# Four-block transformer kernel: batch-wise statistics behind the residuals, projection weights in the second bit check, bias addition ahead of a wait

### Which function is being tuned?

```
x = x + attention0(layernorm(x), ctx)   # 12 heads of 64, 64 keys per batch, layernorms on x, ctx, q and k
x = x + ffn0(layernorm(x))              # ternary weights: silu(x w1) * (x w2), gelu(. h1), gelu(. h2), . w3
x = x + attention1(layernorm(x), ctx)   # 16 heads of 16, masked keys
x = x + moe(layernorm(x))               # 8 experts, each row goes to one of them
```

### Which lines change?

- `tile_moments(order, b)` is new: four BN_STATS, one wait, four BN_AGGR, one wait, for the four tiles of a batch. It has none of the no-operation instructions that `moments` has.
- Attention 0: residual no longer takes statistics. new_stats(b) waits for the four residuals of batch b, calls tile_moments and one add_eps over four columns, and counts a_var up by four. It stands behind query_var(b + 1) in turns 1 and 2; the statistics of batches 2 and 3 both stand behind the last residual.
- The bit checks: fw3 leaves the first check and enters the second. The tail of the first check is broken up between the last residuals, and its take_bits comes before residual(LAST, 2).
- POOL: add_bias(b) stands before keep(b - 1).
- Attention 1: batches 0, 1 and 2 take their statistics together behind their fourth residual; batch 3 keeps them tile by tile.

```diff
+        def tile_moments(order, b):
+            for t in range(b * TT, (b + 1) * TT):
+                order.mark(nc.vector.bn_stats(stats[:, t, 0:6], x_res[:, t, :]))
+            order.join()
+            for t in range(b * TT, (b + 1) * TT):
+                order.mark(nc.vector.bn_aggr(mean_var[:, t, :], stats[:, t, 0:6]))
+            order.join()
...
+                add_bias(b)
                 if b:
                     keep(b - 1)
-                add_bias(b)
...
-                dve.wait_ge(a_o_taken, n + 1)
-                moments(order, n, [x_tile])
-                add_eps(n).then_inc(a_var, 1)
+
+            def new_stats(b):
+                dve.wait_ge(a_o_taken, TT * (b + 1))
+                tile_moments(order, b)
+                add_eps(b * TT, TT).then_inc(a_var, TT)
...
-            steps = bit_steps(Order(dve, f_check_own[0]), 0, (fh1, fw1, fw2, fw3))
+            steps = bit_steps(Order(dve, f_check_own[0]), 0, (fh1, fw1, fw2))
...
                 query_var(b + 1)
+                new_stats(b - 1)
                 if b == 1:
                     dve.wait_ge(ld_ffn, 64)
                 next(steps, None)
...
             residual(LAST, 0)
+            for _ in range(2):
+                next(steps, None)
+            residual(LAST, 1)
             for _ in steps:
                 pass
-            for j in range(1, TT):
-                residual(LAST, j)
-                if j == TT - 2:
-                    take_bits(dve, 0, 0)
-
+            take_bits(dve, 0, 0)
+            residual(LAST, 2)
+            residual(LAST, 3)
+            new_stats(LAST - 1)
+            new_stats(LAST)
...
-                two_products(first, [ps[:, ring_bank(4 * KH + j), 0:D] for j in range(2)], fw3, f_ha,
+                two_products(second, [ps[:, ring_bank(4 * KH + j), 0:D] for j in range(2)], fw3, f_ha,
...
-                        for _ in bit_steps(Order(dve, f_check_own[1]), 1, (fh2,)):
+                        for _ in bit_steps(Order(dve, f_check_own[1]), 1, (fh2, fw3)):
...
-                dve.wait_ge(c_wo_taken, n + 1)
-                moments(r_order, n, [x_tile])
-                add_eps(n).then_inc(c_var, 1)
+                if b == LAST:
+                    dve.wait_ge(c_wo_taken, n + 1)
+                    moments(r_order, n, [x_tile])
+                    add_eps(n).then_inc(c_var, 1)
+                elif j == TT - 1:
+                    dve.wait_ge(c_wo_taken, n + 1)
+                    tile_moments(r_order, b)
+                    add_eps(b * TT, TT).then_inc(c_var, TT)
```

More of the change, by code:

```diff
@@ L1185, in ffn_tensor @@
                     ring_free(pe, i, 4 * KH + j)
-                    product(first, ps[:, ring_bank(4 * KH + j), 0:D], fw3, f_ha, slice(0, D), tokens[j],
+                    product(second, ps[:, ring_bank(4 * KH + j), 0:D], fw3, f_ha, slice(0, D), tokens[j],
                             f_mm_full, swap=True)
```

### Where does the old version spend its time?

The page is one execution under the profiler, slowest core; times in us unless marked ns, Lnnn a source line. Parts: engine busy times, 40 slices in busy tenths (PEclk is TensorE's granted clock), DMA queues, the critical chain, the costliest instruction groups (busy, mean ns, idle before and its releaser), DMA issues.

```text
span 848.2 us, 11381 instructions
## 1 busy us (share of the span) xinstructions
PE 773.4 (91%) x4207; PEld 628.8 (74%) x4207; DVE 450.9 (53%) x866; ACT 254.8 (30%) x502; POOL 188.1 (22%) x180
## 2 busy tenths in 40 slices
PE   5999999978989999999999999979777599999996
PEld 4665666667778878887888787745565499999995
DVE  3564779977942773377238623697966411111111
ACT  1533314221211221122122212366542233333331
POOL 3012343642000110020002000365531212222221
PEclk9999999997999999999999999999997599999998
DMA  9963500003100000000000000081122666666640
GB/s 323 377 202 125 223 0 1 1 0 151 50 1 2 3 2 2 2 2 2 2 2 2 2 2 2 2 349 48 51 74 76 230 237 220 214 209 216 206 145 0
DMA packets 20525, 79.69 MB, mean 94 GB/s; under 512 B 3053, under 2 KB 12400, under 8 KB 15664
## 3 DMA queue, kind: packets, MB, share of 16 engines
q1 hardware_dynamic: 17504, 70.44, 23.9%
q0 software_dynamic: 2944, 8.13, 2.5%
HBM read 72.27 MB, written 18.74 MB: 107 GB/s over the span
## 4 chain that ended last, share of the span: by engine, by line
PE 67%; DVE 21%; issue 6%; ACT 2%; POOL 2%; DMA 1%; DVEq 0%; SPq 0%; POOLq 0%; ACTq 0%
PE ps L1119 28%; PE ps L1805 10%; PE ps L1817 9%; PE ps L493 3%; DVE f_ha_hi L1219 2%; DVE f_raw L1213 2%; DVE head_max L1647 2%; DVE stats L282 2%; PE ps L542 2%; PE ps L479 1%; DVE c_tok L1648 1%; PE ps L571 1%; PE ps L1257 1%; PE ps L1394 1%; DVE a_tok L871 1%
## 5 line engine op out<-in xcount | busy, mean ns | idle before, releaser
L1196 ACT ACTIVATE f_raw<-ps,cols 128x512 f32<-128x512 f32 x96 | 66.2, 690 | 258.9 <-PE ps L1119 231.0
L1119 PE MATMUL ps<-f_hb_hi,fh 128*128 128x512 f32 x256 | 101.2, 395 | 2.5 <-DVE inexact L327 2.5
L1119 PE MATMUL ps<-f_ha_hi,fh 128*128 128x512 f32 x256 | 100.0, 391 | 2.9 <-ACT f_raw L1196 2.9
L1119 PE MATMUL ps<-f_hb_lo,fh 128*128 128x512 f32 x256 | 100.6, 393 | 0.0
L1119 PE MATMUL ps<-f_ha_lo,fh 128*128 128x512 f32 x256 | 99.6, 389 | 0.0
L1805 PEld LDWEIGHTS ps<-xsT,ew 128*128 128x128 f32 x736 | 88.0, 196 | 2.8 <-DVE xsT L1932 1.7
L1805 PE MATMUL ps<-xsT,ew 128*128 128x128 f32 x736 | 88.5, 280 | 1.0 <-DVE xsT L1932 1.0
L1865 ACT ACTIVATE hT<-ps,ew 128x128 f32<-128x128 f32 x184 | 52.4, 369 | 106.4 <-PE ps L1805 106.4
L1817 PE MATMUL ps<-ew,hT 128*128 x368 | 83.2, 380 | 0.0
L1219 DVE CAST f_ha_hi<-f_raw 128x512 fp32r<-128x512 f32 x64 | 33.2, 519 | 89.4 <-ACT f_raw L1196 88.3
L1817 PEld LDWEIGHTS ps<-ew,hT 128*128 128x128 f32 x368 | 68.2, 190 | 8.5
(11 more groups left out here) (239 smaller groups left out, 1272.0 us busy)
## 6 DMA issues: line engine op xcount, KB each, us to landing
ew<-in_ew SPq DMA_DIRECT2D x23, 1028.0 KB, 5.7
fh<-fh_copy SPq DMA_DIRECT2D x2, 4096.0 KB, 14.9
ew<-in_ew SPq DMA_DIRECT2D x1, 8192.0 KB, 23.5
fw<-fw_copy SPq DMA_DIRECT2D x3, 1024.0 KB, 6.9
eb<-in_eb SPq DMA_DIRECT2D x23, 128.0 KB, 2.9
x_res<-in_x SPq DMA_DIRECT2D x4, 512.0 KB, 11.1
rows<-x_res SPq DMA_DIRECT2D x4, 512.0 KB, 3.2
rows<-xn_e SPq DMA_DIRECT2D x4, 512.0 KB, 3.1
```

What stands on the lines that cost most here:

```text
L1119: ins = nc.tensor.matmul(out, *((xk, wk) if swap else (wk, xk)), start=(k == 0 and part == 0), stop=(k == w.shape[1] - 1 and part == 1))
L1196: nc.scalar.activation(f_raw[:, m % 3, :], ps[:, ring_bank(n), :], ACT.Silu if m < KH else ACT.Gelu, scale=col(("w1_s", "h1_s", "h2_s")[m ...
```

### What were the times without the change?

| | us |
|---|---|
| median of 3 runs | 852.33 |
| the three runs | 852.33, 848.77, 852.49 |
| the profiled execution, its own time | 849.95 |
| the profiled execution, its span in the trace | 848.2 |
| PE busy in the span | 773.4 (91%) |
| DVE busy | 450.9 (53%) |
| ACT busy | 254.8 (30%) |
| POOL busy | 188.1 (22%) |

### What did the forecast say?

PE (91% busy) waits most at the end of attention 0, behind DVE and POOL. Terms -2.6 - 2.2 - 4.0 + 2.0 = -6.8, with -2.5 in attention 1, give -9.3 us: forecast 841.5 us, range 836.5 to 847.5.

### Did it help?

Run time went down by 1.3%.

| | before | after |
|---|---|---|
| median of the runs taken with the change, us | 850.55 (4 runs) | 839.60 (4 runs) |
| lowest and highest, us | 848.57 to 852.49 | 837.04 to 840.80 |
| ratio after to before, 95% interval | | 0.9867 [0.9827, 0.9907] |
| the profiled execution, its own time / span, us | 849.95 / 848.2 | 840.62 / 838.8 |

The change makes the kernel faster by 1.3%; the interval leaves out no change. The profiled execution is 9.33 us shorter than the one before. Both kernels ran again beside the experiments, on two chips: 0.9861 [0.9834, 0.9888] and 0.9853 [0.9822, 0.9883]. A ratio is an estimate from all runs of a chip and need not be the quotient of the two medians.

The account below looks back on a forecast made before the run.

Parts of the forecast that it names:

- Bias addition ahead of keep, -2.6: End of attention 0: residual (3, 0) starts some 4.5 us earlier, tile (3, 2) near 188.2, bound by its probabilities; -2.6 us.
- The order around the OR, +0.7: Turn 3 of attention 0: subtract_max 2.4 us late, partly given back by subtractions; +0.7 us, bounds -1.5 to +2.4.
- The rival by which the OR slips in ahead of the bias addition: Attention 0: OR goes first or turn 3's collisions vanish; further 1.5 to 3 us, 12 us off, 839; chance 0.14.
- The first check, -2.2: End of attention 0: one OR less, bits ready near 190, PE's wait for them goes; -2.2 us.
- The clock, -4.0: Last output tiles of attention 0: upper clock level, 2.83 us in place of 4.22 and 5.47; -4.0 us.
- Two late batches of statistics, +2.0: Behind residual (3, 3): 2 x 1.92 us of statistics before DVE's first feed-forward tile; +2.0 us.
- The second check, 0: Behind tile 8 of the feed-forward block: one more OR, 2.3 us, covered by DVE's waits; cost nothing.
- Attention 1, -2.5: Turn 2 of attention 1: joint statistics bring ACT's last exponential and PE's heads of batch 2 2.5 us earlier.
- The rival that ACT holds this place: Attention 1 held by ACT (2.5 back), attention 0 tail at lower clock (4.0 back): 2.8 us off, 848; chance 0.11.
- new half-clock periods: New PE idle places before tile (2, 2) and before fh1, 1.7 us each: 5.9 us off, 845; chance 0.13.
- The signs that I named: Trace signs: right, such as fh1 near 212 and heads of batch 2 2.5 us closer; wrong, such as experts no nearer.
- Slower, 0.04: Clock falls before tile (2, 2), stays at 1.2 GHz to attention 0's end: 9 us more, 859; chance 0.04.

Follow-up runs that it names:

- Experiment 2: Kernel before with one edit, POOL's bias addition ahead of keep: 846.84 us, ratio to the kernel before 0.9948.
- experiment 6: Changed kernel with the OR of turn 2 moved between batch 3's last sum and the feed-forward splits: 837.66 us, ratio to the kernel before 0.9856.
- Experiment 7: Changed kernel with the OR of turns 1 and 2 directly behind the query variance, ahead of the joint statistics: 839.89 us, ratio to the kernel before 0.9842.
- experiment 3: Changed kernel with fw3 back in the first check: 840.90 us, ratio to the kernel before 0.9899.
- experiment 10: Kernel before with only the joint statistics of batches 0 to 2 in attention 1: 847.79 us, ratio to the kernel before 0.9945.
- Experiment 4: Changed kernel with batch 2's joint statistics taken twice behind the last residual of attention 0: 839.35 us, ratio to the kernel before 0.9862.
- experiment 5: Changed kernel with batch 2's joint statistics moved ahead of residual (3, 3): 836.63 us, ratio to the kernel before 0.9854.
- experiment 8: Changed kernel with the moves of experiment 5 and experiment 6 together, run twice: 836.21 and 836.87 us, ratios to the kernel before 0.9838 and 0.9818.

### Why was the prediction right, and where it was not?

The total was right (841.5 forecast, 839.6 measured; 9.3 us off the profiled execution forecast, 9.33 measured), but that the profiled executions agree to the hundredth is luck. Two errors cancel in it: up to fh1 the change gave 9.7 us instead of 6.8, and attention 1 gave 2.6 and lost 3.0 to the clock, instead of giving 2.5. By the medians beside the experiments the change gives 11.2 and 12.2 us, more than 9.3; where the rest comes from in executions without a trace is open. The traces show two places where the clock of the kernel before can fall or not, the last tile of attention 0 (2.6 us) and heads 1 (1.6 us).

*Bias addition ahead of keep, -2.6: the wrong step.* I said that tile (3, 2) would be "bound by its probabilities", which ACT copied by 188.1. It started at 186.07, 4.72 us earlier than before. The copy that I took from the earlier trace rows belongs to the last tile, (3, 3), and only the residual had held (3, 2). The timeline of ACT after shows it:

```profile
186.76 0.38 ACT L840 ACTIVATE a_pT<-ps 128x256 f32<-128x256 f32 x1
```

Tile (3, 2) starts at 186.07, before this copy, right behind PE's transposes at 185.41. Experiment 2 has the same step with the swap alone: counted from tile (2, 2), 3.4 of 4.6 us. There the tile still waits 0.17 us for DVE, whose list is shorter in the change.

*The order around the OR, +0.7: near, for the wrong instruction.* From q_var to subtract_max I had 5.9 us; it was 5.85 in both turns, 2.4 us more than before. The two slow subtractions of turn 3 gave back 2.1 us (2.01 + 2.65 to 0.96 + 1.61). So tile (2, 2) stands 0.3 us further behind q_var than before, 21.82 against 21.52, where I charged 0.7. But what is given back belongs to the swap: experiment 2 has 2.0 us of it without any joint statistics. Joint statistics ahead of the OR cost 2.25 us in turn 3 against experiment 2, and experiment 6 gets 2.0 of them back. I looked at both edits only as one sum, and so missed that the second eats what the first wins. Also, I had the OR wait for the bias addition. The Trainium skill, "SBUF — State Buffer", "Who interferes with whom", lists tensor_scalar among the operations that can take both port pairs, if their operands meet its conditions, and says that issue order decides who blocks. The rows agree, though no run here varies the form of the instruction: the small line 296 TENSOR_SCALAR, issued 0.7 us into the bias addition, was held (1.63 us instead of 0.17), and the OR, at 2.28 us, was not. The rival by which the OR slips in ahead of the bias addition did not occur. Experiment 7 puts the OR first by another order, in which q_rstd and with it the bias addition come later too, and gains nothing; the rival's own case, the OR behind the statistics and ahead of the addition, was not run.

*The first check, -2.2: right.* The wait of 2.24 us is gone, and comes back with fw3 in experiment 3.

*The clock, -4.0: right.* 2.76 and 2.84 us for tiles that took 4.22 and 5.47: -4.1, at granted 1.00 from 170.6 to 212. Experiment 2, with 3.64 us of waiting, keeps the fall for one tile. The size depends on the execution of before that one starts from: against experiment 10, whose tiles take 5.46 and 2.83 us, it is -2.7.

*Two late batches of statistics, +2.0: right.* From the end of tile (3, 3) to DVE's first feed-forward tile it was 2.27 us and is 4.40: +2.1. Experiment 4 shows that what stands there costs its full length, experiment 5 that one of the two batches need not stand there. From the first tile to fh1, taken at 13.2 us, it was 12.75. With this the end of attention 0 is -4.7 - 2.2 - 4.1 + 2.1 - 0.45 = -9.35 of 9.66, and most of the remaining 0.3 is the bit sum, 0.24 us from its start to the tile's instead of 0.45.

*The second check, 0: right.* The added OR changed nothing: fh2 waited 2.51 us before and 2.50 after for the same instruction.

*Attention 1, -2.5: right in mechanism, and in size at equal clock; hidden in the profile.* From heads 0 to heads 2 it took 42.11 us and takes 39.52: -2.6. The rival that ACT holds this place falls with it. Against the two other executions tile by tile it is -4.2, since the shorter wait for heads 1 also spares a fall of the clock; that part I did not think of. But heads 0 came 2.96 us late, with the long stretch. The forecast spoke of new half-clock periods at two places in attention 0, where none came, and not of this one, which was there already and can grow. Experiments 2 and 10 have it, one with statistics tile by tile and one without any other part of the change, and four executions with joint statistics have the short one (experiments 3, 4 and 8). So the joint statistics neither make the long stretch, nor must they be there for it. The sum for the profiled execution agreed only because the end of attention 0 gave as much more as this took.

*The signs that I named.* Of those for right, four came: line 422 right behind the last divide, no wait at residual (3, 0), the tiles of batch 3 at the upper level, fh1 early. Three did not: the OR was neither stretched nor well inside the bias addition, PE's waits before fh1 (1.47 us for DVE, then 0.78 for ACT) name DVE only in part, and heads 2 lie 0.4 us further from the first scores, not 2.5 closer. And one sign for wrong came: the experts start 1.1 us further behind the first scores than before (127.89 against 126.80). It was a poor sign to choose, since that distance also contains what the clock does in all of attention 1.

*Slower, 0.04:* the clock never fell between 170 and 212 in the change.

### What carries over to other kernels?

When a wait is explained by one releaser, ask which tile the released data belong to before taking the next instruction in time as its new bound: here the row next to it in the trace was for the tile after it. Statistics of several tiles taken together save about half of DVE's time, but they earn it only where DVE is in front of PE; put the joint step where DVE stands idle, as in experiment 8, and not behind the last residual. When two edits touch the same place, price each alone: here the swap won 3.0 us ahead of tile (2, 2) and the joint statistics took 2.8 of them back, which the sum of both did not show. And with single effects of 2 us on 840, read distances between the same two instructions, since the median of a handful of runs also holds what the clock did elsewhere.

### What did the runs show of the hardware that was not expected?

A DVE TENSOR_SCALAR over 128x4 elements, 0.17 us by itself, took 1.63 us when it was issued 0.74 us into a GpSimd addition of 128x1024, and 1.28 and 1.29 us when issued 1.09 us into it (experiment 7): it ends when the addition ends. The 1.62 to 1.64 us stand in both turns of all ten executions that have the change's order there. BATCH_NORM_AGGREGATE of four tiles, wholly inside the same addition (152.44 us), took 0.38 us as it does with no addition beside it (193.64), so it is not held. BATCH_NORM_STATS2 of four tiles took 1.41 us with its last 0.6 us beside the addition (experiment 7) and 1.40 beside none.

A stretch at 1.2 GHz in attention 1 lasted some 3.4 us in six of fourteen profiled executions and some 10 us in eight. It begins at the same place of the program, 14 to 16 us behind the first scores, where PE waits for DVE in short pieces (busy 1.74 of 4.00 us in the window above). By the means of the two groups the long one costs 2.5 us at heads 0. The change had it in all three of its profiles, experiment 8 in neither of its two; what decides it was not settled.
